# A four-layer attention block in one stream: six of eight probability tiles of a pair turned by VectorE over DRAM, and the layers joined

## The edit

The loop over layers is unrolled, and the sixteen (layer, batch) passes become one stream. Six tiles of a pair instead of four go over DRAM, two instead of four by TensorE; `prob_t` is single. In the last batch of a layer each pair's columns of the next layer's weights are loaded into `stage`, split, and its position projection and biases made between the tiles. The first pass no longer does the work of a batch before it. The buffer `blocks` is split in two, for the first half of a pair (four tiles) and for the second (two tiles), and so are `moved` and `crossing`.

```diff
-        qk_hi = sb("qk_hi", [P, 2 * H * DH], F32R)
...
+        w_hi = sb("w_hi", [P, 3, H * DH], F32R)
+        w_lo = sb("w_lo", [P, 3, H * DH], F32R)
-        prob_t = sb("prob_t", [P, 2, T, T, P])
-        blocks = sb("blocks", [P, 2, 4, T, 2, Q])
-        moved = sb("moved", [P, 3, 4, T, 2, Q])
+        prob_t = sb("prob_t", [P, T, 2, P])
+        blocks = (sb("blocks0", [P, 4, T, 2, 2, Q]), sb("blocks1", [P, 4, T, 1, 2, Q]))
+        moved = (sb("moved0", [P, 2, 4, T, 2, 2, Q]), sb("moved1", [P, 1, 4, T, 1, 2, Q]))
-        MOVES, TURNS = (0, 2, 4, 6), (1, 3, 5, 7)
-        PV_AT = {1: (0,), 5: (1,)}
+        MOVES, TURNS = (0, 1, 2, 3, 4, 6), (5, 7)
+        kr_at = {(0, 5): 0, (1, 6): 1, (2, 6): 2, (3, 6): 3, (4, 6): 4, (5, 5): 5, (6, 5): 6, (7, 6): 7}
+        bias_at = {(1, 2): 0, (2, 4): 1, (3, 4): 2, (4, 4): 3, (5, 3): 4, (6, 3): 5, (7, 4): 6}
+        def rolls(it):
+            return it % B == B - 1 and it < N_IT - 1
 # sync engine
+                def send(m, g):
+                    sp.wait_ge(s_blk, 6 * m + 2 * g + 4)
+                    sp.dma_start(crossing[g][m % 2].rearrange("b p x -> p b x"),
+                                 blocks[g].rearrange("p b c h t i -> p b (c h t i)")).then_inc(s_sent[g], 16)
+                def fetch(m, g):
+                    if g == 1 and m:
+                        sp.wait_ge(s_pv, 2 * m)
+                    sp.wait_ge(s_sent[g], 16 * (m + 1))
+                    for b in range(4):
+                        sp.dma_start(moved[g][b * Q:(b + 1) * Q, 0 if g else m % 2]
+                                     .rearrange("p a c h t i -> p a (c h t i)"),
+                                     crossing[g][m % 2, b].rearrange("(a j) x -> j a x", a=4))\
+                for it in range(N_IT):
                     for w in range(HP):
+                        m = it * HP + w
+                        if rolls(it):
+                            next_weights(it, w)
+                        send(m, 0)
+                        fetch(m, 0)
+                        if it >= B:
+                            tail_loads(it, w)
+                        send(m, 1)
+                        send_rec(m)
+                        fetch(m, 1)
+                        spread_rec(m)
 # gpsimd, in a batch that prepares the next layer
+                def split_next(it, p):
+                    c = slice(p * P, (p + 1) * P)
+                    pool.wait_ge(s_split_hi, 3 + rolled(it, p) + 1)
+                    pool.tensor_tensor(w_lo[:, :, c], stage[:, 1:4, :], w_hi[:, :, c].bitcast(F32), ALU.subtract)\
+                        .then_inc(s_split, 1)
 # scalar
-                with act.Fori(0, L) as l:
...
+                        if rolls(it) and after(w, s) in bias_at:
+                            bias_out(l + 1, bias_at[after(w, s)], psB)
+                        if rolls(it) and s == 4:
+                            split_next(it, w)
+                        if rolls(it) and after(w, s) in kr_at:
+                            kr_out(it, kr_at[after(w, s)])
 # vector
-                with dve.Fori(0, L) as l:
...
+                        if s in MOVES:
+                            turn_blocks(i)
+                        if i + AHEAD < N_IT * NT:
+                            least(i + AHEAD)
+                        if s == 1 and m + 1 < N_IT * HP:
+                            k_high(m + 1)
+                        if s == 2 and m + 1 < N_IT * HP:
+                            q_low(m + 1)
+                        if rolls(it) and after(w, s) in bias_at:
+                            bias_out(l + 1, bias_at[after(w, s)], psB)
 # tensor
-                with pe.Fori(0, L) as l:
...
+                        if n and (w, s) in out_at:
+                            project_out(n, out_at[w, s])
+                        if s == 1 and m:
+                            prob_v(m - 1, 0)
+                        if roll and (w, s) in kr_at:
+                            position(w, stage[:, 0, :], psB)
```

More of the change, by code:

```diff
@@ L503, in send, with next_weights @@
[L503 to L514, removed]
+                def next_weights(it, p):
+                    l, n = it // B + 1, rolled(it, p)
+                    c = slice(p * P, (p + 1) * P)
+                    if n:
+                        sp.wait_ge(s_kr, HP + n)
+                        sp.wait_ge(s_split, 3 + n)
+                    sp.dma_start(stage[:, 0, :], w_r[l][:, c]).then_inc(s_rin, 16)
+                    sp.dma_start(stage[:, 1:4, :], w_qkv[l].rearrange("d (i n) -> d i n", i=3)[:, :, c])\
+                      .then_inc(s_raw, 16)
@@ L566, in _ @@
[L566 to L575, removed]
-                    sp.sem_inc(s_sent[g], 1)
@@ L577, in _, with tail_loads @@
-                with sp.Fori(0, L - 1) as l:
-                    layer(l, False)
-                layer(L - 1, True)
-                sp.wait_ge(s_T, L * B * NB + 1)
-                sp.wait_ge(s_blk, L * B * NB)
-                sp.wait_ge(s_xlo, L * B + 1)
-                sp.wait_ge(s_done, L * B + 1)
+                def tail_loads(it, w):
+                    l = it // B
+                    if it % B == 0 and w == 2:
+                        sp.wait_ge(s_o, it)
+                        load_o(sp, l)
+                    if it % B == 0 and w == 5:
+                        sp.wait_ge(s_f1c, it * FB)
+                        load_f1(sp, l)
+                    if it % B == 0 and w == 6:
+                        sp.wait_ge(s_f2, it)
+                        load_f2(sp, l)
+                    if it % B == 0 and w == 7:
+                        sp.wait_ge(s_hn, it)
+                        load_rows(sp, l, (0, 1))
+                    if it % B == 1 and w == 0:
+                        load_rows(sp, l, (2, 3, 4))
@@ new lines, in _ @@
+                for part in range(3):
+                    pool.wait_ge(s_split_hi, part + 1)
+                    pool.tensor_tensor(w_lo[:, part], w_raw[part], w_hi[:, part].bitcast(F32), ALU.subtract)\
+                        .then_inc(s_split, 1)
+                k_low(0)
+                for it in range(N_IT):
+                    n = it
+                    for w in range(HP):
+                        m = it * HP + w
+                        if m + 1 < N_IT * HP:
+                            k_low(m + 1)
+                        if n and w == 2:
+                            root(2 * n - 1)
+                            pool.wait_ge(s_w, tail_weights(n))
+                            scale_rows(pool, 2 * n - 1, 0, 1, s_z)
+                        if n and w == 5:
+                            root(2 * n)
+                            scale_rows(pool, 2 * n, 2, 3, s_hn)
+                            residual(n)
+                        if rolls(it):
+                            split_next(it, w)
@@ L701, in relu, with bias_out, split_next @@
                     act.activation(ff[:, f, :], ff_bank[f][:], ACT.Relu, bias=f1_b[:, f:f + 1])\
                         .then_inc(s_f1c, 1)
-                def batch(it, slot, follower):
-                    more = follower is not None
+                def bias_out(l, p, ps):
+                    act.wait_ge(s_bias, l * HP + p + 1)
+                    for r in halves:
+                        act.activation(kr_bias[r, 2 * p + 1, :], ps[halves[1], :], ACT.Copy).then_inc(s_bias_act, 1)
+                def split_next(it, p):
+                    c = slice(p * P, (p + 1) * P)
+                    act.wait_ge(s_raw, 32 + 16 * (rolled(it, p) + 1))
+                    act.activation(w_hi[:, :, c], stage[:, 1:4, :], ACT.Copy).then_inc(s_split_hi, 1)
@@ new lines, in kr_out @@
+                def kr_out(it, p):
+                    act.wait_ge(s_kr, HP + rolled(it, p) + 1)
+                    act.activation(kr_feat[:, p, :], psB[:], ACT.Copy).then_inc(s_krr, 1)
+                for p in range(HP + 1):
+                    if p < HP and p % 2 == 0:
+                        act.wait_ge(s_kr, p + 1 if p < HP - 2 else HP)
+                        act.activation(kr_feat[:, p, :], psS[p % 2][:], ACT.Copy).then_inc(s_krc[0], 1)
+                    if p >= 1:
+                        bias_out(0, p - 1, bias_bank[(p - 1) % 2])
+                    if p == 3:
+                        act.wait_ge(s_raw, 32)
+                    if 3 <= p < 6:
+                        act.activation(w_hi[:, p - 3], w_raw[p - 3], ACT.Copy).then_inc(s_split_hi, 1)
@@ L706, in batch @@
+                q_high(0)
+                for n in range(T):
+                    v_out(0, n, v_first[n])
+                for i in range(AHEAD):
+                    exponential(i)
+                for it in range(N_IT):
+                    n, l = it, it // B
                     for j in range(NT):
                         w, s = j // 8, j % 8
-                        if j + AHEAD < NT or more:
-                            exponential(it, j + AHEAD)
+                        i, m = it * NT + j, it * HP + w
+                        more = it + 1 < N_IT
```

(197 more changed lines are left out.)

719 lines of the change are left out of this document (245 added, 474 removed).

## What the kernel has to compute

```python
L, H, D, DH, DF = (4, 16, 128, 64, 512)      # x is (4, 512, 128)
r = pos_encoding(s_len, D)
for i in range(L):
    q, k, val = jnp.split(h @ W_qkv[i], 3, axis=-1)            # reshaped to (b, s, H, DH)
    kr = (r @ W_r[i]).reshape(s_len, H, DH)
    AC = jnp.einsum('bqhd,bkhd->bhqk', q + u, k)
    BD = jnp.einsum('bqhd,khd->bhqk', q + v, kr)
    prob = jax.nn.softmax((AC + BD) * inv_sqrt_d, axis=-1)
    vec = jnp.einsum('bhqk,bkhd->bqhd', prob, val).reshape(b, s_len, H * DH)
    h = layer_norm(h + vec @ W_o[i], ln1_g[i], ln1_b[i])
    ff = jax.nn.relu(h @ W_ff1[i] + b_ff1[i]) @ W_ff2[i] + b_ff2[i]
    h = layer_norm(ff, ln2_g[i], ln2_b[i])
```

## Where the time went without the edit

| | us |
|---|---|
| median of 3 runs | 2360.7 (2360.36 to 2362.1) |
| profiled execution | 2359.14 |
| its span in the profile | 2357.1 |
| TensorE busy | 2159.4 (92%) |
| VectorE busy | 1593.6 (68%) |
| ScalarE busy | 1427.3 (61%) |
| GpSimd busy | 357.9 (15%) |

### One profiled run, no edit

The page is one execution under the profiler, slowest core; times in us unless marked ns, Lnnn a source line. Parts: engine busy times, 40 slices in busy tenths (PEclk is TensorE's granted clock), DMA queues, the critical chain, the costliest instruction groups (busy, mean ns, idle before and its releaser), DMA issues. The chain is left out here.

```text
span 2357.1 us, 47863 instructions
## 1 busy us (share of the span) xinstructions
PE 2159.4 (92%) x14040; PEld 1411.7 (60%) x14040; DVE 1593.6 (68%) x4291; ACT 1427.3 (61%) x3188; POOL 357.9 (15%) x294
## 2 busy tenths in 40 slices
PE   5998999998989999989999999989989999958998
PEld 2665666653656666645565656536656666548997
DVE  6676768775676768666767787757768776753125
ACT  4665767665666666656656666656656666614542
POOL 4111111111111111112201120211111111111000
PEclk9999999998999999989999999989999999989999
DMA  3454545453454555462555555544545554550000
GB/s 84 144 172 153 170 151 173 152 177 112 154 173 154 173 151 174 147 185 84 173 163 158 165 162 162 162 136 140 167 151 171 157 178 143 170 143 1 0 0 19
DMA packets 397240, 330.19 MB, mean 140 GB/s; under 512 B 43560, under 2 KB 393136, under 8 KB 396464
## 3 DMA queue, kind: packets, MB, share of 16 engines
q1 hardware_dynamic: 396976, 327.06, 45.6%
HBM read 191.15 MB, written 135.79 MB: 139 GB/s over the span
## 5 line engine op out<-in xcount | busy, mean ns | idle before, releaser
L685 ACT ACTIVATE prob<-prob,neg_max 128x512 f32<-128x512 f32 x1024 | 735.7, 719 | 592.0 <-DVE neg_max L818 590.0
L818 DVE CUSTOM_DVE_ANT_0 prob<-bank,kr_bias 128x512 f32<-128x512 f32 x1024 | 679.5, 674 | 465.1 <-PE bank L1016 413.0
L1049 PE MATMUL bank<-moved,v_tok 128*64 128x256 f32 x2064 | 531.3, 403 | 21.7 <-DMA moved<-crossing 20.9
L1049 PE MATMUL bank<-prob_t,v_tok 128*64 128x256 f32 x2064 | 531.4, 403 | 0.0
L1049 PEld LDWEIGHTS bank<-moved,v_tok 128*64 128x64 f32 x2064 | 274.0, 143 | 217.4 <-issue 90.8
L619 POOL TENSOR_TENSOR k_lo<-k_sum,k_hi 128x512 fp32r<-128x512 f32 x128 | 164.0, 1281 | 1424.3 <-DVE k_hi L806 1424.3
L1026 PE MATMUL bank<-ident,prob 128*128 128x128 f32 x2048 | 320.4, 280 | 55.0 <-ACT prob_t L692 55.0
L827 DVE STREAM_TRANSPOSE blocks<-prob 128x512 f32<-128x512 f32 x512 | 356.6, 697 | 11.2 <-DMA crossing<-blocks 9.9
L1026 PEld LDWEIGHTS bank<-ident,prob 128*128 128x128 f32 x2048 | 242.1, 142 | 176.8 <-ACT prob_t L692 88.4
L692 ACT ACTIVATE prob_t<-bank 128x512 f32<-128x512 f32 x512 | 296.5, 579 | 51.0 <-PE bank L1026 51.0
L1016 PE MATMUL bank<-k_hi,q_hi 64*128 64x512 f32 x1024 | 256.0, 496 | 22.8 <-DVE q_lo L796 19.4
(11 more groups left out here) (174 smaller groups left out, 2809.0 us busy)
## 6 DMA issues: line engine op xcount, KB each, us to landing
crossing<-blocks SPq DMA_DIRECT2D x256, 512.0 KB, 3.6
moved<-crossing SPq DMA_DIRECT2D x1024, 128.0 KB, 2.7
rec_row<-rec_out SPq DMA_DIRECT2D x256, 128.0 KB, 3.0
rec_out<-rec_t SPq DMA_DIRECT2D x512, 1.0 KB
v_tok<-in_L_attn_W_qkv SPq DMA_DIRECT2D x4, 1024.0 KB, 7.7
o_w<-in_L_attn_W_o SPq DMA_DIRECT2D x5, 512.0 KB, 4.9
f_w<-in_L_attn_W_ff SPq DMA_DIRECT2D x10, 256.0 KB, 3.5
kr_feat<-in_L_attn_W_r SPq DMA_DIRECT2D x4, 512.0 KB, 4.9
```

Of the source, the lines that this page charges most:

```text
L685: act.activation(prob[:, j % N_PROB, :], prob[:, j % N_PROB, :], ACT.Exp, scale=-1.0, bias=neg_max[:, j % N_PROB:j % N_PROB + 1], accum_ou ...
L818: dve.tensor_tensor_reduce(prob[:, j % N_PROB, :], psS[j % N_SC][:], kr_bias[:, 2 * (w % HP) + a, :], -SCALE, 3e38, ALU.add, ALU.min, neg_ ...
L1049: mm = pe.matmul(to, left, right, start=(n == 0), stop=(n == T - 1))
```

## Timing with the edit

The kernel now needs 9.2% more time.

| | before, us | after, us |
|---|---|---|
| median | 2360.53 (2359.62 to 2362.1, 4 runs) | 2578.55 (2569.82 to 2584.32, 4 runs) |
| span in the profile | 2357.1 | 2568.0 |
| TensorE busy | 2159.4 | 2100.3 |
| VectorE busy | 1593.6 | 1719.9 |
| ScalarE busy | 1427.3 | 1314.1 |

The ratio is 1.092, with a 95% interval of 1.0886 to 1.0954: 9% slower. TensorE and ScalarE have less to do, and the kernel takes 218 us more.

What follows compares the result with a forecast made beforehand. The prediction took TensorE to bound the kernel mid-layer, busy 287.12 of 300 us. It summed 2361 - 105 - 57 - 12 = 2187, rounded up to 2195 us for extra VectorE work, 8 times in 10 between 2125 and 2285.

Steps and rivals of the forecast that it cites:

- it stays hidden, as each fetch has half a pair until its use: Transfers of tiles over DRAM: traffic grows by half, DMA share 0.53 to about 0.75, at no cost in time.
- TensorE's saving, 160 us, of which 105 were counted: Mid-layer: halving TensorE's transposes saves 1.25 us a pair, 160 us over 128 pairs; two thirds, 105 us, were counted.
- a third off for VectorE: Mid-layer: part of TensorE's gain is lost to VectorE, so two thirds of it, 105 us, were counted.
- The way to the other side: VectorE becomes the bound and its in-order waits add up: a pair takes 15.6 us, about 2370 us; chance of slower 0.08.
- 7.7 us for half a pair: VectorE's work in a pair's first four steps: about 7.7 us, over half of the 13.7 us period TensorE would allow.
- The joints and the first tail, 57 + 12 us,: Removing three joints between layers saves 57 us; dropping the first batch's tail on empty data saves about 12 us.
- 19 us a joint: Between layers: of the 37 us that one joint takes, some 19 us should go, its work now between the tiles.

## Afterwards

### Why the prediction was wrong

**The outcome.** 2195 us (2125 to 2285) were forecast, chances 0.90 for faster; measured were 2578.55. The cause is in the transfers of the two extra tiles a pair: with the joined layers kept and only the tiles put back to four over DRAM and four by TensorE, the kernel took 2237.75 us. The joining gave 123 us, and the six crossing tiles cost 341 us. With six tiles crossing but only half of their bytes moved it took 2258.24 us, so it is the moving and not the turning that costs.

**The step that failed** was "it stays hidden, as each fetch has half a pair until its use". It put the growth of the crossing traffic, a DMA share of 0.53 that would become 0.75, at nothing, since a fetch would have half a pair, 7.5 us, before its use. The share was foreseen well enough (0.70), but the fetch is only part of the way, and no durations were set against the 7.5 us. In one pair of the changed kernel the product began with its tiles 12.0 us after their write was issued: 5.3 us until the read back could be issued, and 6.7 from there. Nor did the step ask what the issuing queue does meanwhile. One queue issues a pair's transfers, and in its order it waits twice a pair for a write that it has just issued. The changed kernel's trace has that as a chain of 16.08 us without a gap; the transfers alone, with nothing computed, took 16.0 us a pair in this order, 12.1 with the old sizes, and 10.4 when the same bytes were waited for one pair later. At 12.1 the chain was hidden under a pair of 15.0 us; at 16.0 it can't be, whatever TensorE saves.

**A second limit lies beside it**: from the write of the last tile of a half to the product that wants it. In the changed kernel the first half's write of 1 MB took 5.0 us and its read backs 4.6 us to land; with half the size, in the kernel before, they took 3.6 and 2.7. When the second half's transfers went to GpSimd's queue and the reciprocals were spread a pair later, so that the sync engine's queue waited for one write a pair, that way was still 13.3 us in one pair, and TensorE waited 5.7 us of it. That kernel took 2491.62 us; the changed kernel with TensorE's wait for the tiles left out took 2526.0, and with both edits 2325.57: 87, 52 and 253 us less. So the two together carry about 253 of the 341 us. That may be somewhat high, since the edit also drops waits that the kernel with four and four keeps. The other 88 us weren't taken apart. Half the bytes with all waits kept came within 20 us of four and four, so the other 88 us too may hang on the bytes, by transfers and engines slowing each other; no run tests that.

**TensorE's saving, 160 us, of which 105 were counted**, showed in no run. With half of the crossing bytes and all of VectorE's turns the kernel took 2258.24 us, no better than 2237.75 with four and four, though TensorE was busy 272 of 300 us in place of 287. TensorE was the busiest engine before, but to take work from it was not to take time from the pair. The forecast took a third off for VectorE; nothing at all was left. I put it down to the tighter coupling of VectorE (249 of 300 busy there, and still waiting for TensorE) with the remaining waits; no run isolates it.

**VectorE was the wrong suspect for the loss.** The way to the other side was told as VectorE becoming the bound, with waits for TensorE or a transfer added, and priced at a pair of 15.6 us and 2370 us in all. A pair took 17.1 us. The durations behind its 7.7 us for half a pair stand in the trace before (a score reduction with its read-out 0.76 us, the k sum 0.69, the cast 0.43, the q remainder 0.74), though the rows shown hold only some of them. VectorE was busy 210.66 of 300 us in the changed kernel, less than before, and in the run with half the bytes it made all its turns at 15.0 us a pair. The waits for transfers were named there, but in half a sentence, and not worked out. Whether VectorE would hold a pair at 15.0 us once the transfers are hidden stays open.

**The joints and the first tail, 57 + 12 us,** were right in direction and too small: 123 us, as the kernel with joined layers and four and four showed. By the distances of one pair from the next, a joint and the slower batch behind it cost about 41 us over two usual batches of 117.5 us (153.5 and 122.5); with the layers joined, the batch that prepares the next layer takes 133.9 us for 116.2, so 17.7 us are left and 23 saved, 70 us for three. The first batch is 21 us shorter (124.3 to 103.3), and the start 8 us (69.8 to 61.6): together 99 us. A usual batch takes 116.2 for 117.5, which accounts for part of the rest. I had taken 19 us a joint, and had seen neither the batch behind it nor the start.

The Trainium skill, in "DMA: Bandwidth & Descriptors", "Rules for kernel authors", says that spreading transfers over the queues of several engines gives no bandwidth and only saves issue time. The trace agrees on the bandwidth: with the second half's transfers on GpSimd's queue the stretch from 700 to 1000 us moved 202 GB/s for 201, and the kernel took 2576.13 us. With the reciprocals spread a pair later as well it took 2491.62 us; no run shows how much of that the second queue gave. The same table advises to issue a DMA early, compute, and wait on its semaphore late. The run of transfers alone agrees in kind, though there the transfers overlapped one another and nothing was computed: 10.4 for 16.0 us a pair.

### What to carry to other kernels

Before more work goes to transfers, write down the issuing queue's own loop (issue, landing, issue, landing) with the durations of the trace and compare it with the period it must hide under; a DMA share of 0.5 to 0.7 says nothing of that slack. Where two limits lie close together, an experiment that removes one shows less than its worth (here 52 and 87 us, and 253 for both): remove both before a cause is called small. And measure the parts of a combined change apart: here one was worth 123 us and the other cost 341.

### What the runs showed of the hardware that was not expected

- Waiting for the reciprocals' writes, of 1 KB each, took the sync engine's queue 74.6 us in 17 pairs, 4.4 us each, once the second half's transfers had gone to GpSimd's queue and no longer covered the wait.
- A 512 KB write took 3.6 us to land in the kernel before and 6.2 us in the changed one, where it is issued right behind a 1 MB read back in the same queue; on GpSimd's queue it took 5.0 us, on ScalarE's 3.3 us. That the place behind the read back is the reason isn't shown.
- Transfers alone moved 313 GB/s when waits were a pair late, 214 GB/s in the order of the changed kernel, with the same bytes and one queue: the order made the difference.
